# A separate first turn with a short memset, and gathers that add into the output buffer

## The edit

The first turn has its own order on TensorE, ScalarE and VectorE. Its constants arrive in parts with semaphores of their own; the stacks are copied in two halves by two engines, the scores go to four places in PSUM, and the maxima are split in two groups of four. The weighted sum of the first two row tiles of batch 0 lies in the first turn. GpSimd clears only a third of a partition's row of `slot_dram`, and the zero stores read that piece repeatedly. The gathers add into `t2_all` in the transfer (`compute_op=ALU.add`), the separate adds and their buffers are gone, and the last batch is stored in two parts, after six gathers and after two more. The diff, with parts left out:

```diff
--- before.py
+++ after.py
@@ -327,9 +327,7 @@
         zero = sb("zero", [P, 1])
-        yg_early = [spare[5], spare[6]] + [buffer[:, :, :].rearrange("p r c -> p (r c)") for buffer in (xn, kT)]
         last_rows = probs[:, 5:7, :].rearrange("p n c -> p (n c)")[:, 0:R * ROW].rearrange("p (r c) -> p r c", r=R)
-        yg_late = [buffer[:, :, :].rearrange("p r c -> p (r c)") for buffer in (fl, x1, q, vals)]
         SS = ps("SS", [P, 2048])
@@ -391,21 +389,35 @@
         y_stored = [sem(f"y_stored{n}") for n in range(Y_RING)]
         EARLY = BATCH // 2
-        early_added, late_added = sem("early_added"), sem("late_added")
         out_stored = [sem(f"out_stored{n}") for n in range(2)]
-        early_landed = [sem(f"early_landed{n}") for n in range(EARLY)]
-        late_landed = [sem(f"late_landed{n}") for n in range(BATCH - EARLY)]
-
-        N_FIRST, N_LOADS = 3, 12
-        ZERO_PARTS = 2
+        added = [sem(f"added{b}") for b in range(BATCH)]
+        last_added, LAST_PART = sem("last_added"), 6
+
+        select_loaded, select_cast, wv_loaded, late_stacked = sem("select_loaded"), sem("select_cast"), sem("wv_loaded"), sem("late_stacked")
+        first_split, first_shift, first_chain = sem("first_split"), sem("first_shift"), sem("first_chain")
+        first_score_in = [S[0], S[1], L, S[0], L, VV, L, VV]
+        FIRST_REUSES = {3: 1, 4: 3, 6: 5, 7: 6}
+
+        def first_stacks(h):
+            return stacks[0:STACK, :, h * 512:(h + 1) * 512].rearrange("p n (j t) -> p n j t", j=2)
+
+        def first_selected(h):
+            return SS[0:STACK, h * 1024:(h + 1) * 1024].rearrange("p (j n t) -> p n j t", j=2, n=2)
+
+        N_FIRST, N_LOADS = 3, 10
+        gam_loaded = sem("gam_loaded")
+        ZERO_PIECES = 3
+        zero_width = N_ROWS * ROW // P // ZERO_PIECES
+        zeros = t2_all[:, 0:zero_width]
+        assert zero_width * ZERO_PIECES * P == N_ROWS * ROW
         def rows_of(d):
             return last_rows if isinstance(d, int) and d == BATCH - 1 else rows
-        def pipeline(engine, turn):
-
-
-            turn(0, None, None, 1)
+        def pipeline(engine, turn, first_turn):
+
+
+            first_turn()
             turn(1, 0, None, 2)
...
@@ -460,12 +472,10 @@
                 def zero_slots():
                     sp.wait_ge(zero_set, 1)
-                    for dram, row in ((slot_dram, ROW), (y_dram, C)):
-                        flat = dram.rearrange("(p n) c -> p (n c)", p=P)
-                        width = dram.shape[0] * row // P
-                        for n in range(ZERO_PARTS):
-                            part = slice(n * width // ZERO_PARTS, (n + 1) * width // ZERO_PARTS)
-                            sp.dma_start(flat[:, part], t2_all[:, 0:part.stop - part.start]).then_inc(zeroed, 16)
+                    for dram, row, k in ((slot_dram, ROW, ZERO_PIECES), (y_dram, C, ZERO_PIECES + 1)):
+                        flat = dram.rearrange("(p n) c -> p (n c)", p=P).rearrange("p (k w) -> p k w", k=k)
+                        source = zeros[:, 0:dram.shape[0] * row // P // k]
+                        sp.dma_start(flat, source.unsqueeze(1).broadcast_to((P, k, source.shape[1]))).then_inc(zeroed, 16)
                 def expert(j):
                     return sp.value_load(expert_at[0:1, j:j + 1], min_val=0, max_val=E - 1)
@@ -482,7 +492,12 @@
                 load_t(0)
                 for to, of in ((wqk[:, :], l0_wqk), (bqk[0:PARTS, :], l0_bqk), (bqk[PARTS:P, :], l0_bqk[0:P - PARTS, :])):
                     sp.dma_start(to, of).then_inc(first_loaded, 16)
-                sp.dma_start(cst[:, :], const).then_inc(cst_loaded, 16)
+                sp.dma_start(wv[:, :], l0_wv).then_inc(wv_loaded, 16)
+                selects = AT["select"]
+                sp.dma_start(cst[:, selects], const[:, selects]).then_inc(select_loaded, 16)
+                for part in (slice(0, selects.start), slice(selects.stop, N_CONST)):
+                    sp.dma_start(cst[:, part], const[:, part]).then_inc(cst_loaded, 16)
+                sp.dma_start(gam[:, :], gamma.partition_broadcast(P)).then_inc(gam_loaded, 16)
                 constants()
                 load(0)
                 load_t(1)
@@ -541,8 +556,14 @@
                       .then_inc(y_stored[u % Y_RING], 16)
                 def store_batch(b):
-                    sp.wait_ge(late_added, b - EARLY + 1)
-                    sp.dma_start(batch(out, b), t2_all[:, b * TOK:(b + 1) * TOK]).then_inc(out_stored[1], 16)
+                    if b < BATCH - 1:
+                        sp.wait_ge(added[b], 16 * R)
+                        sp.dma_start(batch(out, b), t2_all[:, b * TOK:(b + 1) * TOK]).then_inc(out_stored[1], 16)
+                        return
+                    for part, landed in ((slice(0, LAST_PART * C), added[b]), (slice(LAST_PART * C, TOK), last_added)):
+                        sp.wait_ge(landed, 16 * (part.stop - part.start) // C)
+                        sp.dma_start(batch(out, b)[:, part], t2_all[:, b * TOK + part.start:b * TOK + part.stop])\
+                          .then_inc(out_stored[1], 16)
                 for u in range(FRONT):
                     load_fixed(u)
@@ -566,7 +587,7 @@
                         store_batch(EARLY + u - LAST_AT_ONCE)
                 for n in range(N_UNITS - 1 - LAST_AT_ONCE, BATCH - EARLY):
                     store_batch(EARLY + n)
-                sp.wait_ge(out_stored[1], 16 * (BATCH - EARLY))
+                sp.wait_ge(out_stored[1], 16 * (BATCH - EARLY + 1))
             @block.tensor
             def _(pe):
@@ -575,6 +596,7 @@
                 def value_bias():
                     pe.wait_ge(const_loaded, 16 * N_LOADS)
                     pe.wait_ge(bias_cast, 1)
+                    pe.wait_ge(shift_ready, 2)
                     pe.matmul(L[:, 0:P], bv_block[:, :], wr[:, :], start=True, stop=True).then_inc(bias_psum, 1)
                 def a_qk(b):
@@ -792,12 +814,14 @@
                     if d is not None:
                         B_early(a_weighted, 0, 0, a)
                     A(a_select)
-                    if c is None:
-                        A(a_values, c)
-                    B_early(a_weighted, 0, 1)
+                    if d is not None:
+                        B_early(a_weighted, 0, 1)
+                    else:
+                        B_early(a_weighted, 1, 0)
                     A(a_scores, 0)
                     A(a_scores, 1)
-                    B_early(a_weighted, 1, 0)
+                    if d is not None:
+                        B_early(a_weighted, 1, 0)
                     B_early(a_weighted, 1, 1)
                     A(a_scores, 2)
                     A(a_scores, 3)
...
@@ -863,10 +883,76 @@
                             for n in range(2):
                                 a_weighted(a, w, n)
-                a_qk(0)
-                pe.wait_ge(const_cast, 1)
-                value_bias()
-                pipeline(pe, turn)
+                def first_values(of):
+                    for r in of:
+                        last = pe.matmul(VV[:, r * P:(r + 1) * P], xT[:, r * P:(r + 1) * P], wv[:, :], start=True, stop=True)
+                    return last
+
+                def first_scores(r):
+                    if r == 0:
+                        pe.wait_ge(stacked, 1)
+                        pe.wait_ge(late_stacked, 1)
+                    elif r == 5:
+                        pe.wait_ge(v_ready, 1)
+                    elif r in FIRST_REUSES:
+                        pe.wait_ge(max_done, FIRST_REUSES[r])
+                    for h in range(2):
+                        last = pe.matmul(first_score_in[r][:, h * 512:(h + 1) * 512], k_stack[0:STACK, r * P:(r + 1) * P],
+                                         q_stack[0:STACK, h * 512:(h + 1) * 512], start=True, stop=True)
+                    last.then_inc(e_psum, 1)
+
+                def first_shifts(h):
+                    pe.wait_ge((first_split, split_ready)[h], 1)
+                    for r in range(R // 2 * h, R // 2 * (h + 1)):
+                        last = pe.matmul((S[0], L)[h][STACK:STACK + SHIFT, r * P:(r + 1) * P], max_parts[:, r, :],
+                                         ident_b[:, :], start=True, stop=True)
+                    last.then_inc((first_shift, shift_psum)[h], 1)
+
+                def first_scores_t(u):
+                    if u < 2:
+                        pe.wait_ge(shift_ready, 1)
+                    else:
+                        pe.wait_ge(exp_done, u - 1)
+                    if u == R // 2:
+                        pe.wait_ge(shift_ready, 2)
+                    h, j = u // 4, 2 * (u % 4)
+                    for n in range(2):
+                        last = pe.matmul(S[(u + 1) % 2][:, n * 512:(n + 1) * 512],
+                                         q_stack[0:STACK + SHIFT, (j + n) * P:(j + n + 1) * P],
+                                         k_stack[0:STACK + SHIFT, h * 512:(h + 1) * 512], start=True, stop=True)
```

(184 more changed lines are left out.)

## The program it belongs to

```python
# x: (8, 32, 32, 128), all float32; 8 batches of 1024 tokens, 128 channels
q, k, v = xf @ Wq + bq, xf @ Wk + bk, xf @ Wv + bv        # Wq, Wk: 128x16, Wv: 128x128
attn = softmax(einsum('bic,bjc->bij', k, q))              # 1024x1024 in each batch
x = gamma * (attn @ v) + x
t = x as tokens
t = t + linear_attention(layernorm(t))                    # 8 heads of 16; softmax of keys over tokens,
                                                          # of queries over channels; context, Wr, br
h = layernorm(t)
p = softmax(h @ gate_w + gate_b); idx = argmax(p)         # 8 experts, top 1
pos = place of the token in its expert; kept = pos < 1280
buf[idx, pos] = h                                         # scatter, tokens past the capacity are dropped
ybuf = relu(buf @ w1 + b1) @ w2 + b2                      # 128 -> 512 -> 128 for each expert
t = t + nan_to_num(ybuf[idx, min(pos, 1279)] * (prob * kept))
```

## The kernel as it stood

| what | value |
|---|---|
| time, median of 3 runs | 547.01 us (543.63 to 547.15) |
| the profiled execution's own time | 541.98 us |
| its span | 539.8 us |
| TensorE matmuls busy | 476.0 us (88%) |
| VectorE busy | 371.8 us (69%) |
| ScalarE busy | 287.2 us (53%) |
| GpSimd busy | 229.1 us (42%) |
| chain that ended last, by engine | PE 61%, DVE 11%, issue 7%, POOL 7%, DMA 6%, ACT 4% |
| 0 to 14 us: PE busy, granted clock | 1.85 us, 1.00 |
| 14 to 44 us: PE busy, granted clock | 22.25 us, 0.72 |
| 44 to 85 us: PE busy, granted clock | 37.38 us, 0.96 |
| 440 to 480 us: PE busy, POOL busy | 40.00 us, 30.92 us |
| 480 to 540 us: PE busy, POOL busy | 37.84 us, 37.36 us |

### Profiler output for the unedited kernel

How to read it: one execution, slowest core, us unless ns; L and a number is a source line. 1 busy time by engine, 2 the same in 40 slices (tenths; PEclk the granted TensorE clock), 3 DMA queues, 4 the chain that set the end, 5 groups by cost and what they waited for, 6 DMA issues and landing times.

```text
span 539.8 us, 11545 instructions
## 1 busy us (share of the span) xinstructions
PE 476.0 (88%) x3498; PEld 395.8 (73%) x3498; DVE 371.8 (69%) x1125; ACT 287.2 (53%) x595; POOL 229.1 (42%) x206
## 2 busy tenths in 40 slices
PE   1778899999999999999998998968799999998770
PEld 0337767967967976976976986957689999998660
DVE  2623947986886896896887787446698565767664
ACT  1252175385376377268258358225657666667550
POOL 5100123127227246245335435444532168856874
PEclk9858999999999999999999999979999999999995
DMA  5595200100110020020020011751134566666745
GB/s 157 228 432 248 79 2 1 44 36 21 50 49 17 22 80 15 15 88 10 20 88 10 22 50 46 215 142 31 49 91 147 164 187 179 197 216 184 231 144 176
DMA packets 33869, 56.41 MB, mean 105 GB/s; under 512 B 7073, under 2 KB 23201, under 8 KB 33313
## 3 DMA queue, kind: packets, MB, share of 16 engines
q1 hardware_dynamic: 29152, 45.35, 25.4%
q0 software_dynamic: 4672, 10.53, 6.4%
HBM read 31.01 MB, written 24.85 MB: 103 GB/s over the span
## 4 chain that ended last, share of the span: by engine, by line
PE 61%; DVE 11%; issue 7%; POOL 7%; DMA 6%; ACT 4%; SPq 1%; POOLq 1%; DVEq 0%; ACTq 0%
PE VV L649 20%; PE L L769 8%; PE SS L755 8%; DMA slot_dram<-rows,slot_i 5%; PE SS L616 4%; PE SS L634 3%; DVE neg_max L1240 3%; PE VV L670 2%; PE L L661 2%; PE L L710 2%; PE VV L606 2%; PE L L722 2%; DVE k_max L1297 2%; POOL vals L1177 1%; PE VV L677 1%
## 5 line engine op out<-in xcount | busy, mean ns | idle before, releaser
L649 PEld LDWEIGHTS VV<-v,probs 128*128 128x128 f32 x1024 | 123.5, 195 | 7.9 <-issue 3.2
L649 PE MATMUL VV<-v,probs 128*128 128x129 f32 x1024 | 125.7, 280 | 0.0
L1135 POOL DMA_INDIRECT slot_dram<-rows,slot_i x56 | 57.1, 1020 | 74.4 <-DMA slot_dram<-rows,slot_i 70.5
L1240 DVE TENSOR_REDUCE neg_max<-SS 128x1 f32<-128x1024 f32 x64 | 75.3, 1211 | 12.8 <-PE SS L616 12.3
L755 PE MATMUL SS<-probs,w1s 128*128 128x256 f32 (+1 forms) x320 | 69.4, 360 | 2.1 <-ACT probs L986 1.1
L997 ACT ACTIVATE probs<-SS,b1s 128x256 f32<-128x256 f32 (+1 forms) x160 | 59.2, 454 | 20.6 <-PE SS L755 19.7
L769 PE MATMUL L<-w2s,probs 128*128 (+1 forms) x528 | 65.4, 276 | 0.7 <-ACT probs L997 0.7
L769 PEld LDWEIGHTS L<-w2s,probs 128*128 128x128 f32 x528 | 64.1, 192 | 2.6 <-issue 1.1
L921 ACT ACTIVATE probs<-SS 128x1024 f32<-128x1024 f32 x64 | 62.3, 1036 | 3.9 <-PE SS L634 3.9
L755 PEld LDWEIGHTS SS<-probs,w1s 128*128 128x128 f32 x320 | 54.0, 191 | 8.3 <-issue 2.6
L1094 POOL TENSOR_SCALAR var_eps<-mv 128x8 f32<-128x8 f32 x16 | 4.0, 253 | 99.2 <-DVE mv L1275 94.0
(11 more groups left out here) (204 smaller groups left out, 887.5 us busy)
## 6 DMA issues: line engine op xcount, KB each, us to landing
w1s<-in_w SPq DMA_DIRECT2D x38, 256.0 KB, 2.9
y_dram<-t_all SPq DMA_DIRECT2D x2, 2848.0 KB, 26.3
xT<-in_xt SPq DMA_DIRECT2D x8, 512.0 KB, 3.3
xb<-in_x SPq DMA_DIRECT2D x8, 512.0 KB
y_dram<-probs SPq DMA_DIRECT2D x32, 128.0 KB, 1.8
xg<-slot_dram SPq DMA_DIRECT2D x24, 129.0 KB, 2.3
slot_dram<-t_all SPq DMA_DIRECT2D x1, 2870.5 KB, 16.9
slot_dram<-t_all SPq DMA_DIRECT2D x1, 2870.0 KB, 10.5
```

The costliest lines, as they stand in the source:

```text
L649: last = pe.matmul(V[w % 2][:, n * (C + 1):(n + 1) * (C + 1)], probs[:, j, (2 * w + n) * P:(2 * w + n + 1) * P], v1[:, j, :], start=(j == ...
L1135: pool.indirect_dma_start(slot_dram, bass.IndirectOffsetOnAxis(ap=slot, axis=0), rows_of(d)[:, r, :], None)\
L1240: v.tensor_reduce(neg_max[:, r:r + 1], S[r % 2][:, :], AX.X, ALU.max, negate=True)\
```

## A guess before measuring

The prediction took the serial first turn and GpSimd's gathers and stores at the end to set the time. Gains of 11 us and 4.5 us sum to 15.5: 547.0 - 15.5 = 531.5 us, range 525 to 541 us.

## Measured

The kernel now needs 2.1% more time.

The change makes the kernel slower: 557.13 us, the median of 4 runs (555.11 to 558.33), beside 545.37 us before (543.63 to 547.15); the ratio is 1.0212, with a 95% interval of 1.0158 to 1.0266. Before, a fourth run of 543.73 us has come to the three of the table, which moves the median from 547.01 us.

The account below looks back on a forecast made before the run.

Parts of the forecast that it names:

- The first turn: Serial fill before turn 1: constant wait removed, stack copy halved, exponentials after four maxima; turn 1 near 33 us, 11 us earlier.
- lighter by half a weighted sum: Turn 1: half of the weighted sum placed among the first turn's exponentials no longer burdens it; no separate size given.
- The stores that fill the two tables with zeros: Zero stores near the start: begin some 6 us earlier, so they should not become a new wait.
- The work taken away at the end: End of kernel: GpSimd's add and stores, VectorE's last add and a shorter final store make 5 us, counted as 4.5.
- GpSimd's add and two stores among the gathers: GpSimd after 488.96 us: add of 2.36 us and a store, some 3 us together, plus a second store of 0.6 us.
- The last add on VectorE: After the last gather lands at 535.47 us: VectorE's add of 1.23 us goes, and the final store is shorter.
- The price of the adding gather: Gathers at the end: pitch kept near 1.25 us; accumulating may land a little later, so 4.5 of 5 us counted.
- The way to a slower time that the prediction named itself: GpSimd's 64 gathers at 1.8 us instead of 1.25 add some 26 us: about 557 us; slower by over 1%: chance 0.04.

## Afterwards

### Why the prediction was wrong

The forecast was 531.5 us (525 to 541 us), a gain of 15.5 us; the kernel took 557.13 us beside 545.37 us before, a loss of 11.8 us. The main cause: GpSimd issues the 64 gathers one behind the other, and with the addition in the transfer each takes 1.54 us instead of 0.94 us. With that one argument taken out of the changed kernel, it took 525.99 us, 31.1 us less. That is 17.6 us less than the 543.61 us of the kernel before on the same chip, so the gain that the forecast counted on, 15.5 us, was there; the price of the adding form was twice as large.

**The first turn, forecast at 11 us: right, and if anything too small.** With the first turn alone the kernel took 529.89 us beside 543.61 us, a gain of 13.4 us by the ratio; the profiled executions differ by 11.8 us. The mechanism was the forecast one. VectorE no longer waits for the last constant, so the products that select the parts of queries and keys, with which a turn opens, start at 8.16 us instead of 14.00 (5.8 us earlier, forecast 4.5; 1.5 us of it were not foreseen, as the very first product starts at 4.63 us instead of 6.11). From there to the first maximum took 1.4 us less (forecast 0.9), and from there to the first exponential 5.0 us less (forecast 4.5). From the first exponential to turn 1 it took 3.7 us more, which was foreseen without a number. Turn 1 was forecast to begin near 33 us and began at 35.19, 8.6 us earlier than before. The forecast also said that turn 1 would be lighter by half a weighted sum, and turn 2 began 11.8 us earlier (74.77 against 86.59 us). The last scatter still came 11.5 us earlier (409.19 against 420.73 us). The granted clock of TensorE was 0.76 in the mean from 14 to 35 us, so part of that work was done at the lower of its two levels, 1.2 GHz.

**The stores that fill the two tables with zeros, expected to start earlier and to cause no new wait: right.** They were issued from 11.11 us instead of 18.79 and had landed by 45 us; the first scatter into the table came at 110.97 us, 11.7 us earlier than before.

**The work taken away at the end, forecast at 4.5 us: about right in size, but not in every place.** The changed kernel with copying gathers took 525.99 us, and copying gathers with the old adds and stores behind the same first turn took 529.89 us: 3.9 us less, and 5.0 us less by the ratios. The forecast had two parts. GpSimd's add and two stores among the gathers of the last four batches were to go, 3.6 us: from the first gather of batch 4 to the last gather of all it took 39.6 us instead of 43.6, so this part gave 4.0 us. The last add on VectorE was to go and the last store to be shorter, over 1 us: the add is gone, but from the start of the last gather to the end of the span it took 6.8 us instead of 6.9, so this part gave next to nothing.

**The price of the adding gather, counted as half a microsecond of later landing: this is the step that failed.** The forecast kept the pitch of 1.25 us, read from gathers that copy, and so took the operation's new form to be free where it is issued. It cost 31.1 us. That the cost is more than what the slack could take is arithmetic on the rows: 64 gathers at 0.59 us more in the mean (1556 against 970 ns) make 37.5 us; the kernel with copying gathers had waits of 2.12 and 10.06 us around batch 4, the changed one waits of 3.90 and 3.88 us, so 4.4 us were taken up; the stream from first to last start grew by 32.0 us (127.2 against 95.2 us), and as it began 3.2 us earlier in the changed run, the two profiled spans differ by 29.1 us. The Trainium skill's page "DMA: Bandwidth & Descriptors", section "SWDGE vs HWDGE vs iDMA", says that an accumulating transfer must be issued by GpSimd, and that there software builds the descriptors of each transfer before any byte moves. By that rule the issue is where a new form would have to be priced first, and the trace agrees: the duration on GpSimd rose from 0.94 to 1.54 us, and halving the bytes left it at 1.54. The same page's section "Anatomy of one DMA — SWDGE (gpsimd) path" calls the generation of descriptors a small part of a transfer's fixed cost. Here the time on the issuing queue decided: landings with a median of 3.5 us overlapped, while issues of 1.54 us stood one behind the other. How much of the 1.54 us is the generation of descriptors no run shows.

**The way to a slower time that the prediction named itself** was this very mechanism, a gather every 1.8 us and 557 us; measured were 1.85 us and 557.13 us. That the total agrees so closely is in part luck: its first turn was 2.4 us too small, its loss in the gathers (26 us) about 5 us too small, and it started from 547.0 us where the kernel before has a median of 545.37. A time slower by over 1% was given a chance of 0.04 though no row had a single adding gather in it, and the stream of gathers already had its own end on the chain. A price that no row shows, on 64 instructions in a row on the path, called for a far higher chance and a range up to that time.

**Not foreseen: GpSimd's store of batch 3 in front of the gathers of batch 4.** It waits for the landing of gathers just issued, which leaves GpSimd idle for 3.90 us, and another 3.88 us pass before the next gather. With copying gathers it costs nothing, as batch 4 had to wait for an expert's result until 479.45 us anyway. With adding gathers the stream is the path, and the gaps count: with the store one batch later the kernel took 551.41 us, ratio 1.0113 instead of 1.0212, some 5 us with an interval of about 4 us to each side.

What stays open is why the adding form costs most of its extra time whatever its rows: 64 rows instead of 128 saved 0.12 us of 0.60, and half of the bytes in each row saved nothing.

### What to carry to other kernels

To move an addition from an engine into a transfer is a saving only if the issuing engine has the time: here it took 3.9 us of work and waits off the end and put 0.6 us on each of 64 instructions of a queue that was itself on the path. Where a change gives an instruction a form that no row of the profile shows, price it by one run with and without that form before counting what it removes. And count the slack of a serial stream before adding to it: this one had about 12 us of waits in 96 us, and 38 us were put on it.

### What the runs showed of the hardware

- An indirect gather of 128 rows of 512 bytes into on-chip memory kept GpSimd for 0.94 us as a copy and for 1.54 us with an addition; with 256 bytes a row (of another table) 1.54 us, with 64 rows 1.42 us. Back to back, 0.30 us lay between two of them.
- The adding form went out as one packet for each row: the queue's packets rose by 7168 = 64 x 112 and fell by 64 x 64 when each gather had half of the rows, which leaves 16 for a copying gather of 128 rows. The median from issue to landing was 3.5 us, and 3.1 us for copies to the same place.
- With adding gathers the DMA engines were busier in each of three stretches of 20 us from 440 to 500 us, and in two of them for fewer bytes: their share was 0.86, 0.83 and 0.87 at 203, 190 and 231 GB/s, and 0.76, 0.68 and 0.73 at 241, 216 and 199 GB/s with copying ones. Other transfers ran beside the gathers in all of them.
- A wait for a landing on GpSimd's queue cost more than the wait: between the store behind it and the next gather, with four register loads and waits between them, another 3.88 us passed. In three other kernels with adding gathers it was 3.50 us (the gathers with the old first turn), 3.45 us (half of the bytes) and 3.96 us (half of the rows), after waits of 3.67, 3.48 and 1.83 us. So it did not grow with the wait, and both vanished together when the store was moved.
